# A recurrent-attention and mixture-of-experts layer on eight cores: new joints between the stages, sums that begin at the second key tile, output projection in single passes

### What is the reference?

```python
xn = layernorm(x)                                   # x: (16, 2048, 1024) f32
# attention, on xn
a = layernorm(xn) * ln_w + ln_b
q, k, v = a @ Wq + bq, a @ Wk + bk, a @ Wv + bv     # 16 heads of 64
q, k = l2norm(q), l2norm(k)
state = q
for _ in range(2):                                  # two steps, same k and v
    att = softmax(state @ k.T)
    state = att @ v
s = xn + state @ Wo + bo
# experts, on xn: 8 experts, low-rank offsets of one shared base, best two by gate
t = rmsnorm(xn) * norm_w
weights = top-2 of softmax(t @ gate_w.T), renormalised
h1 = t @ w1.T + 2 * (t @ a1[e].T) @ b1[e].T         # h3 alike
out_e = (silu(h1) * h3) @ w2.T + 2 * (... @ a2[e].T) @ b2[e].T
g = silu(sum_e weights[e] * out_e)
result = x + s * g
```

### What does the change do?

In step one of attention the 16 projection passes of a unit lie at other key tiles, two of the groups ahead of the similarities, and ScalarE takes the inverse square root of two jobs in one pair of instructions of 1024 columns. `sums_of` lets a unit's sums begin at key tile 1, `sums_out` first copies both PSUM banks as a whole and frees them with that, and the remaining arithmetic is done from SBUF in more instructions. The output projection makes one pass in each of the key tiles 0 to 7. The last eight output halves get buffers of their own (`tx`), loaded during attention and prepared in it; the low-rank matmuls of the experts and their selection come between output halves 23 and 24; the fused expert weights are allowed in earlier. In the front stage of entry 0 two tiles are in flight instead of one, value products come four tiles later and the eight jobs at the end; the front stage of entry 1 makes the value products by halves of the weight. The diff, cut to its core:

```diff
 def job_passes(step, u, c):
-    j = 8 + 2 * u + (c >= 6)
-    if step == 1 or j >= NJ:
-        return None
-    if c < 2:
-        return j, range(4 * c, 4 * c + 4)
-    if 6 <= c < 14:
-        return j, range(c - 6, c - 5)
-    return None
+    j = 8 + 2 * u + (c >= 8)
+    passes = {0: range(0, 4), 1: range(4, 8), 8: range(0, 1), 11: range(1, 4), 12: range(4, 5), 13: range(5, 8)}
+    return (j, passes[c]) if step == 0 and c in passes and j < NJ else None
+def inverses(step, u):
+    return [j for j in (7 + 2 * u, 8 + 2 * u) if step == 0 and j < NJ]
...
 def proj_passes(step, u, c):
-    return (u - NPAIR - 1, range(4 * c, 4 * c + 4)) if step == 1 and c < 2 and u > NPAIR else None
+    return (u - NPAIR - 1, range(c, c + 1)) if step == 1 and c < ND and u > NPAIR else None
 def sums_of(c):
-    return ((), (), (0, 1), (2, 3))[c] if c < 4 else (c,)
+    return ((), (0,), (1, 2), (3,))[c] if c < 4 else (c,)
...
+def ready_at(u):
+    ns = [u - NPAIR] if u >= NPAIR else []
+    if u >= 26:
+        ns.append(u - 2)
+    if u in (27, 29):
+        ns.append(30 + (u - 27) // 2)
+    return ns
+READY = {n: k for k, n in enumerate(n for u in range(NU) for n in ready_at(u))}
+LATE = 24
 def early_jobs(b, i):
     if b == 0:
-        if i == NT:
-            return [6, 7]
-        if i >= 4 and i % 4 < 2:
-            return [2 * (i // 4) - 2 + i % 4]
-        return []
-    if i == 0:
+        return {NT - 4: [0, 1], NT - 3: [2], NT - 2: [3], NT - 1: [4], NT: [5, 6, 7]}.get(i, [])
+    if i == 8:
         return [0, 1]
-    return [i // 2 + 1] if i % 2 == 0 and i <= 12 else []
+    return [i - 7] if 8 < i <= 14 else []
+def value_parts(b, i):
+    return [(i, 0), (i, 1)] if b == 0 else [(2 * (i % 8), i // 8), (2 * (i % 8) + 1, i // 8)]
...
+    x2d, nxd, nsd = (r4(2048 * n, D, BF16) for n in range(3))
+    def x2_of(b, i):
+        return x2d if b == 0 and i % 2 else x2b
+    def nx_buf(b, i):
+        return nxd if b == 0 and i % 2 else nxb
+    def nxs_of(b, i):
+        return nsd if b == 0 and i % 2 else nxs
...
+                if u == 25:
+                    e.wait_ge(d_mm, 2 * NT * b + 16)
+                    for n in range(LATE, NU):
+                        i, cols = n // 2, slice(512 * (n % 2), 512 * (n % 2 + 1))
+                        e.dma_start(out=tx[n - LATE], in_=x_h[b, 128 * i:128 * (i + 1), cols]).then_inc(tx_ld, 16)
...
+                if u == 31 and b + 1 < NB:
+                    e.wait_ge(s_mm, NX * (b + 1) - NT)
+                    for n, dst in enumerate((lnwbc, lnbbc)):
+                        e.dma_start(out=dst, in_=rows_h[n, :].partition_broadcast(128)).then_inc(c_rows, 16)
...
+            e.wait_ge(s_mm, NX * (b + 1))
+            if b + 1 < NB:
+                e.dma_start(out=nwbc, in_=rows_h[2, :].partition_broadcast(128)).then_inc(c_rows, 16)
+            for n in range(LATE, NU):
+                i, cols = n // 2, slice(512 * (n % 2), 512 * (n % 2 + 1))
+                e.wait_ge(d_res, 2 * NT * b + n + 1)
+                e.dma_start(out=ssp[b, i][:, cols], in_=tx[n - LATE]).then_inc(tx_st, 16)
+            if b + 1 < NB:
+                e.wait_ge(l_v, 6 * NT * (b + 2))
+            routing_in(1)
+            for i in range(LATE // 2 - 3, LATE // 2):
                 tile_stored(e, b, i)
+            late_stored(e, b)
...
-            e.wait_ge(av_mm, NX * (b + 1))
+            e.wait_ge(v_rdy, (NPAIR + NU) * (b + 1))
...
+            for h in range(2):
+                if i == 8 * b * h:
+                    e.wait_ge(wv_ld[h], 16 * (b + 1))
+            parts = value_parts(b, i)
+            first_of_two(e, rot["T", b, parts[-1][0]])
             take(e, r)
             for c in range(ND):
-                for h in range(2):
-                    mm = e.matmul(pair(r)[:, 512 * h:512 * (h + 1)], x2T[:, i, c, :],
-                                  wv[:, D * c + 512 * h:D * c + 512 * (h + 1)],
+                for n, (k, h) in enumerate(parts):
+                    mm = e.matmul(pair(r)[:, 512 * n:512 * (n + 1)], x2T[:, k, c, :],
+                                  wv[:, 512 * (ND * h + c):512 * (ND * h + c + 1)],
                                   start=(c == 0), stop=(c == ND - 1))
...
-            for i in range(NT + 1):
-                if b == 0:
-                    if i < NT:
-                        transposes(0, i)
+            if b == 0:
+                for i in range(NT):
+                    transposes(0, i)
                     if i == 1:
-                        e.wait_ge(c_pool, 96)
+                        e.wait_ge(c_pool, 32)
                     if i >= 1:
                         logits(0, i - 1)
-                        early(early_jobs(0, i - 1))
-                        values(0, i - 1)
-                elif i < NT:
-                    early(early_jobs(b, i))
-                    values(b, i)
+                    if i >= 4:
+                        values(0, i - 4)
+                logits(0, NT - 1)
+            for i in range(NT - 4 if b == 0 else 0, NT):
+                early(early_jobs(b, i))
+                values(b, i)
             early(early_jobs(b, NT))
...
+                first = j is not None and c in (11, 13)
+                if first:
+                    project(*j)
                 if t + 2 < NX:
                     sims(t + 2)
-                j, q, n, w, d = (f(step, u, c) for f in (job_passes, sums_at, norm_at, length_at, proj_passes))
-                if j is not None:
+                if j is not None and not first:
...
-            freed(e, rot["D", b, NU - NPAIR - 2])
-            freed(e, rot["L", b, NU - 1])
-            for d in range(NU - NPAIR - 1, NU):
-                out_claim(d)
-                out_project(d, range(ND))
...
+            freed(e, rot["D", b, LATE - 2])
+            freed(e, rot["L", b, NU - 1])
+            for d in range(LATE - 1, NU):
+                out_claim(d)
+                out_project(d, range(ND))
+                if d == LATE - 1:
+                    low_rank_in(0)
...
-                q = sums_at(step, u, c - 3)
-                if q is not None:
-                    inverse(q)
+                js = inverses(step, u)
+                if js and c == 10:
+                    freed(e, sums_place(b, js[-1]))
+                    e.activation(rqs(js), rqs(js), AF.Ln).then_inc(j_ln, len(js))
+                if js and c == 12:
+                    e.wait_ge(j_ln, NJ * b + js[-1] + 1)
+                    e.activation(rqs(js), rqs(js), AF.Exp, scale=-0.5).then_inc(j_rs, len(js))
...
-                e.tensor_copy(dens[0:64, :], acc[0][64:128, :])
-                e.tensor_copy(dens[64:128, :], acc[1][0:64, :]).then_inc(a_den, 1)
-                e.wait_ge(a_den, g + 1)
-                for h in range(2):
-                    rows = slice(64 * h, 64 * h + 64)
-                    mm = e.scalar_tensor_tensor(avs[rows, :], dens[rows, :], bqk[rows, 16 + p:17 + p],
-                                                acc[h][rows, :], op0=ALU.mult, op1=ALU.add)
-                mm.then_inc(a_av, 1)
+                e.tensor_copy(avs, acc[0])
+                e.tensor_copy(second, acc[1]).then_inc(a_av, 1)
+                e.wait_ge(a_av, g + 1)
+                e.tensor_copy(dens[0:64, :], avs[64:128, :]).then_inc(a_den, 1)
+                e.tensor_copy(dens[64:128, :], second[0:64, :]).then_inc(a_den, 1)
+                e.wait_ge(a_den, 3 * g + 1)
+                e.tensor_copy(avs[64:128, :], second[64:128, :]).then_inc(a_den, 1)
             def divided(step, u):
                 p, ch = unit_of(step, u)
                 g = 2 * NU * b + NU * step + u
+                e.wait_ge(a_den, 3 * g + 3)
+                e.scalar_tensor_tensor(avs, dens, bqk[:, 16 + p:17 + p], avs, op0=ALU.mult, op1=ALU.add
+                                       ).then_inc(a_sum, 1)
                 e.reciprocal(rden, dens).then_inc(a_rec, 1)
                 e.wait_ge(a_rec, g + 1)
-                e.wait_ge(a_av, g + 1)
+                e.wait_ge(a_sum, g + 1)
...
+                for n in ready_at(u):
+                    out_ready(n)
...
-            sums_out(1, NU - 1)
-            divided(1, NU - 1)
-            for n in range(NU - NPAIR - 1, NU):
-                if n >= NU - NPAIR:
-                    out_ready(n)
-                out_half(n)
-            if b + 1 < NB:
-                scales_all(b + 1)
...
+            sums_out(1, NU - 1)
+            out_half(LATE - 1)
+            divided(1, NU - 1)
+            select(0)
+            for n in range(LATE, NU):
+                out_half(n)
+            if b + 1 < NB:
+                scales_all(b + 1)
```

More of the change, by code:

```diff
@@ L117, in rotation_order @@
                 if i >= 1:
[L118 to L121, removed]
+                    use_at(5, "G", b, i - 1)
+                if 4 <= i < NT:
+                    use("V", b, i - 4)
             elif i < NT:
+                for j in early_jobs(b, i):
+                    use("J", b, j)
+                use("V", b, i)
```

(144 more changed lines are left out.)

60 lines of the change are left out of this document (26 added, 34 removed).

### What does the profiler show before the change?

How to read it: one execution, slowest core, us unless ns; L and a number is a source line. 1 busy time by engine, 2 the same in 40 slices (tenths; PEclk the granted TensorE clock), 3 DMA queues, 4 the chain that set the end, 5 groups by cost and what they waited for, 6 DMA issues and landing times.

```text
span 4625.9 us, 66240 instructions; the slowest of 8 cores (4603.5 to 4625.9 us)
## 1 busy us (share of the span) xinstructions
PE 4179.6 (90%) x19200; PEld 1613.3 (35%) x19200; DVE 2873.6 (62%) x3866; ACT 2634.8 (57%) x3064; POOL 635.7 (14%) x780
## 2 busy tenths in 40 slices
PE   5888888899996999999979888888999989999998
PEld 2322222233332444444433222223333334444443
DVE  5455554677874676767653555546677656666666
ACT  3688888888881222222226888888888711212121
POOL 3323222100000111111112222221000000000110
PEclk8999999999998999999989999999999999999999
DMA  6255741001115465545440000010001243646453
GB/s 144 40 64 72 84 52 46 15 14 42 59 61 166 142 177 169 174 167 177 147 119 8 5 10 5 6 37 1 14 28 37 80 152 132 194 134 196 135 189 120
DMA packets 106689, 418.30 MB, mean 90 GB/s; under 512 B 15792, under 2 KB 15792, under 8 KB 96304
## 3 DMA queue, kind: packets, MB, share of 16 engines
q0 software_dynamic: 62176, 287.68, 23.8%
q1 hardware_dynamic: 44176, 126.38, 8.9%
HBM read 418.04 MB, written 72.88 MB: 106 GB/s over the span
## 4 chain that ended last, share of the span: by engine, by line
PE 71%; DVE 12%; issue 7%; ACT 5%; DMA 4%; DVEq 0%; SPq 0%; ACTq 0%; POOL 0%; POOLq 0%
PE ps L891 18%; PE ps L789 17%; PE ps L774 9%; PE ps L922 9%; PE ps L769 5%; DVE r L1296 3%; ACT r L1035 3%; PE ps L713 3%; PE ps L897 2%; PE ps L906 2%; PE ps L937 2%; DVE r L1292 2%; DVE r L1291 2%; DMA r<-wfb 2%; PE ps L701 2%
## 5 line engine op out<-in xcount | busy, mean ns | idle before, releaser
L1035 ACT ACTIVATE r<-ps 128x1024 bf16<-128x1024 f32 x2048 | 1981.1, 1023 | 287.7 <-PE ps L789 176.7
L789 PE MATMUL ps<-r 128*128 128x512 bf16 x4096 | 1188.6, 382 | 78.0 <-DVE r L1296 77.2
L891 PE MATMUL ps<-r 128*128 128x512 bf16 x4096 | 938.7, 383 | 64.5 <-DVE r L1475 34.9
L774 PE MATMUL ps<-r 128*128 128x512 bf16 x2048 | 607.4, 378 | 23.1 <-ACT r L1035 20.1
L1069 ACT ACTIVATE r<-ps 128x512 f32<-128x512 f32 x256 | 152.9, 597 | 820.2 <-PE ps L897 816.1
L891 PEld LDWEIGHTS ps<-r 128*128 128x128 bf16 x4096 | 401.2, 99 | 554.4 <-issue 87.2
L789 PEld LDWEIGHTS ps<-r 128*128 128x128 bf16 x4096 | 360.2, 98 | 528.9 <-issue 223.1
L769 PE MATMUL ps<-r 64*128 64x512 bf16 x2048 | 401.3, 387 | 108.3 <-ACT r L1035 107.4
L922 PE MATMUL ps<-r 128*128 128x512 bf16 x2048 | 484.6, 380 | 0.8 <-DVE r L1446 0.8
L645 POOL DMA_DIRECT2D r<-wfb x256 | 135.2, 529 | 2531.6 <-PE ps L906 1553.7
L1303 DVE RECIPROCAL r<-r 128x512 f32<-128x512 f32 x128 | 428.1, 3345 | 0.7 <-DVE r L1348 0.4
(11 more groups left out here) (135 smaller groups left out, 3808.6 us busy)
## 6 DMA issues: line engine op xcount, KB each, us to landing
r<-wfb POOLq DMA_DIRECT2D x256, 608.0 KB, 4.6
r<-w2b POOLq DMA_DIRECT2D x64, 1024.0 KB, 7.1
r<-x SPq DMA_DIRECT2D x96, 512.0 KB, 6.1
wfb<-wf POOLq DMA_DIRECT2D x32, 608.0 KB, 7.7
ssp<-r SPq DMA_DIRECT2D x32, 512.0 KB, 3.0
r<-ssp SPq DMA_DIRECT2D x32, 512.0 KB, 6.7
out<-r SPq DMA_DIRECT2D x32, 512.0 KB, 4.2
w2b<-w POOLq DMA_DIRECT2D x8, 1024.0 KB, 15.4
```

Source lines behind the costliest of these rows:

```text
L774: mm = e.matmul(pair(r)[:, 512 * h:512 * (h + 1)], kp[u % 2][h][:, 128 * c:128 * (c + 1)], qp[u % 2][h], start=True, stop=True)
L789: mm = e.matmul(acc[h], v[:, c, 64 * h:64 * h + 128], att[t % 4][:, 512 * h:512 * (h + 1)], start=(c == 0), stop=(c == NT - 1))
L891: e.matmul(pair(r)[:, 512 * br:512 * (br + 1)], w[:, D * br + 128 * c:D * br + 128 * (c + 1)], nx[n][:, :, c, :], start=(c == 0), stop=False)
L1035: e.activation(att[t % 4], pair(r), AF.Exp).then_inc(pair_free[r[0]], 2)
```

### What were the times without the change?

| | |
|---|---|
| median of 3 timed runs | 4627.66 us (4620.91 to 4783.05) |
| profiled execution, its own time | 4627.5 us |
| span of its slowest core (core 6) | 4625.9 us |
| spans of all cores | 4603.5 to 4625.9 us |
| PE (TensorE) busy | 4179.6 us, 90% |
| DVE (VectorE) busy | 2873.6 us, 62% |
| ACT (ScalarE) busy | 2634.8 us, 57% |
| POOL (GpSimd) busy | 635.7 us, 14% |
| mean granted TensorE clock | 0.978 to 0.981 of full |

### What was expected?

The prediction took TensorE, 90% busy, to bound the kernel. Gains of 45 + 10 + 45 + 10 + 12 = 122 us, less 10 for overlaps and new waits, took 112 us off: 4516 us, 8 in 10 between 4450 and 4600 us.

### What happened to the run time?

New time over old: 1.0066, so slower.

The changed kernel takes 4657.6 us in the median of five runs (4649.5 to 4848.9), against 4627.66 us before. The ratio of the two is 1.0066 with a 95% interval of 1.0044 to 1.0089: it is slower by 0.7%, and the prediction had 4516 us. In some runs one die or both ran at a lower clock and took longer, and all ratios, and the times given for the experiments, are from the other runs. The profiled execution took 4657.6 us, with a span of 4656.0 us on its slowest core (core 7); PE was busy for 4205.2 us and DVE for 2885.8 us. Both are within 1% of before.

A forecast was written before the change was run, and what follows sets the result against it.

The forecast's parts named there:

- the sentence on step two of attention: Step two of attention, TensorE 98% busy: spreading the projection passes moves no work away; about 10 us gained for both entries.
- "still fits": Step two of attention: VectorE, 79% busy, gets about one microsecond more per unit and still fits.
- The strongest case against: Attention: VectorE's longer chain and passes bunched at key tiles 11 and 13 hold up ScalarE, costing 90 us; about 4673 us.
- Step one: Step one of attention: early copy, earlier sums and joined inverses save 0.8 us in each of 56 units, 45 us.
- The joints to the experts: Attention to experts: buffers loaded during attention save about 28 us at the first joint, an estimated 17 us at the second.
- The joint between the entries: Between the two entries, idle 15 us in 50: the split value weights give perhaps 10 us.
- The start: Start of the kernel: double buffers soften a wait of 23.7 us, jobs moved to the end give part back; 12 us gained.

### Why was the forecast wrong, and what the main cause is?

The forecast was 4516 us, 112 us faster; the change made the kernel 0.7% slower (ratio 1.0066, 1.0044 to 1.0089), at 4657.6 us.

**The main cause.** Making one output-projection pass in each of key tiles 0 to 7, instead of four in each of the first two, completes an output half about six key tiles later. (An attention unit is a pair of heads with 512 queries, and goes over 16 key tiles.) VectorE works in a fixed order, in which it adds that half before it prepares the operands of the next attention unit. It therefore stands idle for 6.0 us per unit (138.3 us in 23 units of entry 0), and TensorE then waits 3.7 us (164.1 us in 44 waits) before the next unit's similarities. Behind 38 of the 44 waits the granted TensorE clock is below full for a few us, and PE is busy longer besides. With the four passes put back alone the kernel took 4427.6 us, 0.9576 of the time before (0.9548 to 0.9604). With the single passes kept, and only VectorE's adding of the half moved behind its preparation of the next unit, it took 4433.3 us, 0.9589 (0.9561 to 0.9616). With the single passes alone added to the kernel before it took 4840.8 us, 218 us more, in a single run and so without an interval.

**The step that failed** was the sentence on step two of attention: spreading the passes "moves no work away; about 10 us" gained. The work indeed stayed, and the term measured +189 us (563.7 to 664.1 us and 562.5 to 651.0 us), because the passes were counted by their length on TensorE and not by who waits for the last of them. The row on which the sentence stood, PE 98% busy, says that TensorE then waited for nobody; it doesn't say how much later VectorE's inputs may come. It was also read in a stretch behind the ninth unit: in the nine units ahead, which have no projection, PE was busy in 148 of 166 us, or 89%, and it is there that the change gained 11.4 us in entry 0. The timeline of before had the answer on the order of work, from VectorE's adding of the half to its last cast for the next unit:

```profile
1225.25 0.69 DVE L1348 TENSOR_TENSOR r<-ps,r 128x512 f32<-128x512 f32 x1
...
1233.57 0.68 DVE L1323 CAST r<-ps 64x512 bf16<-64x512 f32 x1
```

From the start of the adding to the end of the casts these are 9.0 us. A unit took 17.3 us, and the next unit's similarities are issued two key tiles before its end, at about 15.1 us. A half that is complete after 8 of 16 key tiles, at about 8.7 us, makes the next unit ready at 17.7 us: about 2.5 us too late. This is an estimate from those rows, and the wait measured 3.7 us, since in the changed kernel VectorE needs 10.1 us behind the last pass, its new separate sum among them, and TensorE has 6.4 us of its unit left there. That VectorE's longer work "still fits" was counted by its share of busy time; the amount did fit (13 us more in 23 units), the order did not.

**The strongest case against** had VectorE's longer chain and the passes bunched at key tiles 11 and 13 as the danger, with 90 us lost and 4673 us. The total came within 16 us of that by luck, for another reason: with both of these left in, and only the four passes back, the kernel took 4427.6 us, the lowest of all that were tried but for the noise. The longer chain even pays. Taken out as before (two partial copies and two sums from PSUM), with the rest of the change kept, the kernel took 4793.3 us, since TensorE waited 184.0 us for the banks instead of 25.6 us.

**What was right.**
- Step one was to gain 45 us through the earlier start of the sums, the early copy and the joined inverses; it gained 39.5 and 34.2 us in the two entries, 74 us, so the direction held and the size was too small. TensorE's waits for the taking-out fell from 50.0 to 14.9 us in the two steps together, and its waits for ScalarE's exponentials from 106.4 to 59.9 us. With the old taking-out put back the two steps were 20 and 19 us longer, so the early copy is worth 39 us of it. How the rest divides was not tried.
- The joints to the experts were to gain 45 us by loading the last residual halves during attention. The first went from 57.4 to 27.0 us; the second, with the experts and the end behind it, gained 12.8 us: 43 us together. At the first joint the mean clock also rose, from 0.73 to 0.94.
- The joint between the entries was to give 10 us, and the stage with it gave 10.3 us. That is luck in part: from the last transpose of the experts' stage to the first similarities of entry 1 it was 131.0 us before and 113.4 us now, 17.6 us less, and the expert stage ahead of it took 7.3 us more.
- The start was to give 12 us and gave 31.6 us: the first similarities came at 152.9 us instead of 184.5 us, and the mean clock up to there was 1.00 instead of 0.88. PE idled 18.5 us less and was busy for 13 us less with the same 713 matmuls; that the clock belongs to the gain was not in the sum. The wait from which the term was read, 23.7 us, is TensorE's wait for its first tile. It lies at the very start and is still 22.6 us long, so the double buffers did not soften it, and the gain came from elsewhere.

No run tried the joints and the start by themselves; these are gains of stages. Together the stages gained 159 us where 112 us were forecast for them. The forecast failed on one term of wrong sign, larger than all others.

**How the loss divides between the wait and the clock** can be read within the changed kernel. A unit with a projection took 17.0 us with the four passes back, where there was neither the wait nor a lower clock. In the changed kernel 42 of TensorE's 44 waits are 3.7 us long and two 4.1 us, and six of those of 3.7 us were not followed by a lower clock. Two of these, one unit apart:

```profile
3337.39 0.59 PE L848 MATMUL ps<-r 128*128 128x512 bf16 x2 [3.71 <-DVEq L1419]
3358.09 0.59 PE L848 MATMUL ps<-r 128*128 128x512 bf16 x2 [3.71 <-DVEq L1419]
```

From the first to the second the granted clock is 1.00, and the unit took 20.7 us. Of the five units that begin with such a wait and have another wait behind them, four took 20.7 to 21.1 us and one, with 2.75 us of waiting for the taking-out in it, 23.6 us; the 37 units that began at a lower clock took 22.3 us in the mean. As an estimate from these, the wait itself costs 3.7 us and the clock about 1.6 us of the 5.3 us lost per unit, so about 80 and 35 us of the 120 us by which this stretch of entry 0 is longer than with the four passes back.

**What stays open** is why six waits of the same length were not followed by a lower clock, and how the 159 us gained outside step two divide among the parts of the change, but for the early copy.

### What carries over to other kernels?

When work is moved to a later place in one engine's program, look up who consumes its last piece, and what that consumer does next in its own fixed order; the price of a delay is paid there. Either the producer keeps its date or the consumer's wait is moved behind its urgent work: both brought the same 0.96 of the time before. A stretch whose main engine is 98% busy has little to give and much to lose: this one gained 8 us of 397 with the four passes kept, and lost 112 us with the single ones. A change made of several parts is best tried part by part, since here one line hid a gain of 4%.

### What did the runs show of the hardware?

A wait of about 4 us in each attention unit brought TensorE's clock down nearly every time: in the 6 us behind 38 of the 44 waits the mean granted clock was 0.51 to 0.78, and behind six, equally long, it stayed at 1.00. Windows of the changed kernel around the wait from 1151.0 to 1155.4 us (start:end, length, PE, PEld, DVE, ACT, POOL busy, granted clock, DMA share, GB/s):

```profile
1145.00:1151.00 6.00, 5.97 (x28) 2.11 (x26) 5.41 (x9) 5.67 (x6) 0.00 (x0) 1.00 0.00 1
1151.00:1155.40 4.40, 0.33 (x2) 0.03 (x1) 3.98 (x5) 1.08 (x2) 0.00 (x0) 0.88 0.01 4
1155.40:1160.00 4.60, 4.59 (x11) 1.63 (x12) 1.93 (x4) 2.07 (x3) 0.00 (x0) 0.50 0.00 0
1160.00:1165.00 5.00, 5.00 (x22) 2.21 (x21) 1.71 (x4) 4.08 (x4) 0.00 (x0) 0.89 0.00 0
1165.00:1174.00 9.00, 8.97 (x42) 3.52 (x41) 5.36 (x9) 8.50 (x9) 0.00 (x0) 1.00 0.40 117
```

Before the wait the clock is granted in full, which is 2.4 GHz; behind it, it is at 0.50, which is 1.2 GHz, and pairs of matmuls start 0.85 us apart instead of 0.43 us until about 1160.9 us. Only the first two of the eight projection passes fall into this slow stretch, but all eight come later for it, and VectorE with them. This is one of the five longest of these stretches. The Trainium skill, "TensorE: Matmul & The Clock Gate", Part 1, names these two levels and calls the lower one the default, from which activity releases the clock; this trace agrees in this unit, at 0.50 after the idle stretch and 1.00 once PE has been busy again. In the kernel before, the units with a projection ran at a mean clock of 1.00.

VectorE did nothing of its later, ready work while it stood 6.54 us in front of the output half: the copy at L1409, which needs nothing from the projection, started 0.89 us after the adding at L1443 did. With the adding moved behind it, the same copy followed the taking-out without idle time. By the table at the head of the Trainium skill's page "TensorE: Matmul & The Clock Gate" VectorE's queue is strictly first in, first out; the trace agrees with that.

Copying first from PSUM and working from SBUF has a price that is smaller than its count of instructions suggests: a copy of 128x512 f32 from PSUM took 0.69 us and one of 64x512 f32 from SBUF 0.42 us, while the kernel before paid 0.69 us for a copy of 64x512 f32 from PSUM. The Trainium skill, "VectorE: DVE Perf Modes", section "Why PSUM operands drop a tier", holds that f32 copies from PSUM are kept to the slowest rate, for want of a second read port; the durations here agree in direction.
